# Attention with one load of keys and queries for two uses, maxima 20 scores ahead, a third half-sum buffer, and folds issued later

### What is the reference?

```python
c6 = silu(c) @ Wc + bc
sh_msa, sc_msa, g_msa, sh_mlp, sc_mlp, g_mlp = split(c6, 6)
xm = modulate(ln(x), sh_msa, sc_msa)
q = (xm @ Wq + bq).reshape(B, S, NH, DH)
k = (xm @ Wk + bk).reshape(B, S, NH, DH)
v = (xm @ Wv + bv).reshape(B, S, NH, DH)
w = softmax(einsum('bqhc,bkhc->bhqk', q / DH, k))
y = einsum('bhqk,bkhc->bqhc', w, v).reshape(B, S, H)
x = x + g_msa * (y @ Wo + bo)
xm2 = modulate(ln(x), sh_mlp, sc_mlp)
x = x + g_mlp * (gelu(xm2 @ W1 + b1) @ W2 + b2)
```

### What was edited?

Keys and queries had two copies in SBUF, one for the maxima and one for the scores, each loaded by itself. Now both uses read one: eight key buffers (two groups of four) and three query buffers. Keys of the next group are loaded in the iterations 0, 1 and 2 of a group. The maxima run 20 scores ahead in place of 12 (12 in iteration 0 at first, growing to 20), so the row of maxima comes eight scores earlier. The half sums have three buffers in place of two, and each fold is issued after the first half of the next quad's first pair sum: the fold of the halves then comes a quad later than before, and the product with ones two tiles later. The diff, cut to its core:

```diff
-LEAD, BEFORE = 12, 3
+EARLY_LEAD, LEAD, BEFORE = 12, 20, 3
...
-def maxima_spaces(sh, late):
-
-    return [*sh.space[1:3], *late.space[0:2]], [sh.space[0], late.space[2]]
+def key_spaces(sh, late):
+
+    return [*sh.space[1:3], *late.space[0:2], late.space[4]]
+
+
+def query_spaces(sh, late):
+
+    return [sh.space[0], *late.space[2:4]]
...
-                if k == NBLK - 2:
-                    sp.wait_ge(t_done, KT * (NBLK - 1))
-                    load_early(qs0, sh.q_parts, Q_PARTS, 0, next_in)
                 if k == NBLK - 1:
-                    sp.wait_ge(t_done, KT * NBLK)
-                    load_early(ks0, sh.k_parts, K_PARTS, 0, next_in)
                     sp.wait_ge(em_taken, EARLY_ROW + 1)
-                    sp.dma_start(qs0[STACK:STACK + 1, :, :].rearrange("a h n -> a (h n)").bitcast(F32),
+                    sp.dma_start(qm[0][STACK:STACK + 1, :, :].rearrange("a h n -> a (h n)").bitcast(F32),
                                  late.neg_max_row[:, :].bitcast(F32)).then_inc(next_in, 16)
...
-def due_sum(b):
+def maxima_issued(i, s):
+
+    scores = N_SC * i + s
+    return EARLY_LEAD + scores + min(scores, N_SC) * (LEAD - EARLY_LEAD) // N_SC
+
+
+def maxima_at(i, s):
+
+    return [(1 + g // N_MAX, g % N_MAX) for g in range(maxima_issued(i, s), maxima_issued(i, s + 1)) if 1 + g // N_MAX < N_IT]
+
+
+def row_at(i, s):
+
+    return i + 1 < N_IT and maxima_issued(i, s) <= N_MAX * (i + 1) + BEFORE - 1 < maxima_issued(i, s + 1)
+
+
+def due_sums(b):
 
 
 
 
 
     if b >= N_BLOCKS - 3:
-        return LAST_HALF + b - (N_BLOCKS - 3)
-    return (b - 8) // 4 if b >= 8 and b % 4 == 0 else None
+        first = LAST_HALF + b - (N_BLOCKS - 3)
+        return (first - 1, first) if first == LAST_HALF else (first,)
+    return ((b - 9) // 4,) if b >= 9 and b % 4 == 1 else ()
...
-        km_space, qm_space = maxima_spaces(sh, late)
-        km, qm = [t.parts for t in km_space], [t.parts for t in qm_space]
-        ks = [late.space[4].parts] + [sb(f"ks{c}", [STACK + 1, HPG, TOK], F32R) for c in range(1, BPB)]
-        qs = [late.space[3].parts, sb("qs1", [STACK + 1, HPG, TOK], F32R)]
+        w1_space, x_space = key_spaces(sh, late)[0:BPB], query_spaces(sh, late)[2]
+        keys = [t.parts for t in key_spaces(sh, late)] + [sb(f"keys{c}", [STACK + 1, HPG, TOK], F32R) for c in range(BPB + 1, 2 * BPB)]
+        queries = [t.parts for t in query_spaces(sh, late)]
         vs = sb("vs", [P, NKT, P])
         probs = sb("probs", [P, RING, HPG, TOK])
 
-        first_sum = sb("first_sum", [P, 4, HPG, TOK])
-        second_sum = [sb("second_sum", [P, HPG, TOK]), late.wo]
+        half_sum = [sb(f"half_sum{n}", [P, HPG, TOK]) for n in range(3)]
+        first_sum = [sb(f"first_sum{n}", [P, HPG, TOK]) for n in range(2)]
+        second_sum = [sb("second_sum0", [P, HPG, TOK]), late.wo]
...
         def first_home(c):
-            return first_sum[:, (0, 1, 2, 0)[c - LAST_QUAD] if c >= LAST_QUAD else c % 4, :, :]
+            if c >= LAST_QUAD:
+                return (half_sum[2], first_sum[0], first_sum[1], half_sum[2])[c - LAST_QUAD]
+            return half_sum[c // 2 % 3] if c % 2 == 0 else first_sum[c // 2 % 2]
 
         def second_home(c):
             if c >= LAST_QUAD:
-                return (second_sum[0][:, :, :], first_sum[:, 3, :, :], second_sum[0][:, :, :], first_sum[:, 1, :, :])[c - LAST_QUAD]
-            return second_sum[c % 2][:, :, :]
+                return (second_sum[0], half_sum[0], second_sum[0], half_sum[1])[c - LAST_QUAD]
+            return second_sum[c % 2]
...
-            def load_km(group, c):
-                load_stacked(sp, km[c], sh.k_parts, K_PARTS, group, c * TOK, km_in[c])
-
-            def load_ks(group, c):
-                load_stacked(sp, ks[c], sh.k_parts, K_PARTS, group, c * TOK, ks_in[c])
+            def load_keys(group, c):
+                u = (BPB * group + c) % (2 * BPB)
+                load_stacked(sp, keys[u], sh.k_parts, K_PARTS, group, c * TOK, key_in[u])
 
             def load_v(group, c):
                 row, col = group // G * S + c * TOK, group % G * P
                 sp.dma_start(vs[:, c * CHUNK:(c + 1) * CHUNK, :],
                              sh.v_rows[row:row + TOK, col:col + P].rearrange("(t p) n -> p t n", p=P)).then_inc(v_in[c], 16)
 
-            def load_qm(i):
-                load_stacked(sp, qm[i % 2], sh.q_parts, Q_PARTS, i // BPB, i % BPB * TOK, qm_in[i % 2])
-
-            def load_qs(i):
-                load_stacked(sp, qs[i % 2], sh.q_parts, Q_PARTS, i // BPB, i % BPB * TOK, qs_in[i % 2])
+            def load_q(i):
+                load_stacked(sp, queries[i % 3], sh.q_parts, Q_PARTS, i // BPB, i % BPB * TOK, q_in[i % 3])
 
             def load_row(i):
                 sp.wait_ge(m_taken, ring.count["row", i])
-                sp.dma_start(qs[i % 2][STACK:STACK + 1, :, :].rearrange("a h n -> a (h n)").bitcast(F32),
+                sp.dma_start(queries[i % 3][STACK:STACK + 1, :, :].rearrange("a h n -> a (h n)").bitcast(F32),
                              neg_max_row[:, :].bitcast(F32)).then_inc(row_in[i % 2], 16)
+
+            def next_v(i, c):
+                sp.wait_ge(av_done, NKT * i + CHUNK * (c + 1))
+                load_v(i // BPB + 1, c)
 
             def iteration(i):
                 group, qt = i // BPB, i % BPB
                 more_groups = group + 1 < B * G
                 if i + 2 < N_IT:
                     if i:
-                        sp.wait_ge(m_done, ring.count["max", i, N_MAX - 1])
-                    load_qm(i + 2)
-                if i + 1 < N_IT:
-                    if i:
                         sp.wait_ge(s_done, N_SC * i)
-                    load_qs(i + 1)
-                for c in range(BPB - 1 if qt == BPB - 1 else BPB):
-                    if qt == BPB - 2 and more_groups:
-                        sp.wait_ge(m_done, ring.count["max", i + 1, HPG * TT * (c + 1) - 1])
-                        load_km(group + 1, c)
-                    if qt == BPB - 1 and more_groups:
-                        sp.wait_ge(s_done, N_SC * i + HPG * CHUNK * (c + 1))
-                        load_ks(group + 1, c)
-                        sp.wait_ge(av_done, NKT * i + CHUNK * (c + 1))
-                        load_v(group + 1, c)
-                if i + 1 < N_IT:
-                    load_row(i + 1)
+                    load_q(i + 2)
+                if more_groups:
+                    for c in ((0,), (1,), (2, 3), ())[qt]:
+                        load_keys(group + 1, c)
                 if qt == BPB - 1 and more_groups:
-                    c = BPB - 1
-                    sp.wait_ge(s_done, N_SC * (i + 1))
-                    load_ks(group + 1, c)
-                    sp.wait_ge(av_done, NKT * (i + 1))
-                    load_v(group + 1, c)
-
-            load_v(0, 0)
-            for c in range(1, BPB):
-                load_ks(0, c)
+                    next_v(i, 0)
+                    next_v(i, 1)
+                load_row(i + 1)
+                if qt == BPB - 1 and more_groups:
+                    next_v(i, 2)
+                    next_v(i, 3)
+
+            for c in range(BPB):
...
-            def first_pair(c):
+            for u in range(BPB, 2 * BPB):
+                pool.memset(keys[u][STACK:STACK + 1, :, :].bitcast(F32), 1.0).then_inc(ones_row, 1)
+            pool.wait_ge(ones_row, BPB)
+
+            def first_free(c):
                 h = c // 2
-                if h >= 2 and c % 2 == 0:
-                    pool.wait_ge(d_done, h - 1)
-                if h >= 2 and c % 2 == 1:
+                if c % 2 == 0 and h >= 3:
+                    pool.wait_ge(d_done, h - 2)
+                if c % 2 == 1 and h >= 2:
                     pool.wait_ge(half_folded, 16 * (h - 1))
-                for hs in PAIR:
-                    pool.wait_ge(p_done, HPG * (4 * c + 1) + hs.stop)
-                    pool.tensor_tensor(first_home(c)[:, hs, :], probs[:, 4 * c % RING, hs, :],
-                                       probs[:, (4 * c + 1) % RING, hs, :], ALU.add).then_inc(first_ready, 1)
+
+            def first_pair(c, hs):
+                pool.wait_ge(p_done, HPG * (4 * c + 1) + hs.stop)
+                pool.tensor_tensor(first_home(c)[:, hs, :], probs[:, 4 * c % RING, hs, :],
+                                   probs[:, (4 * c + 1) % RING, hs, :], ALU.add).then_inc(first_ready, 1)
 
             def second_pair(c):
-                q = c - LAST_QUAD
-                if q == 1:
-                    pool.wait_ge(half_folded, 16 * LAST_HALF)
-                elif q > 1:
-                    pool.wait_ge(d_done, LAST_HALF + q - 1)
-                elif c >= 2:
-                    pool.wait_ge(*quad_done(c - 2))
+                if c < LAST_QUAD + 1:
+                    if c >= 2:
+                        pool.wait_ge(*quad_done(c - 2))
+                else:
+                    pool.wait_ge(d_done, LAST_HALF + (-1, 1, 0)[c - LAST_QUAD - 1])
...
             for c in range(N_QUADS):
```

(159 more changed lines are left out.)

4 lines of the change are left out of this document (1 added, 3 removed).

### Where does the old version spend its time?

One profiled execution on the slowest core, in us unless ns is written; L12 is line 12 of the kernel. 1 busy time (PEld: TensorE's weight loads), 2 busy tenths in 40 slices (PEclk: granted clock), 3 DMA queues, 4 the chain that ended last, 5 costly groups with the idle time before them and its releaser, 6 DMA issues. The chain is left out here.

```text
span 2950.9 us, 38105 instructions
## 1 busy us (share of the span) xinstructions
PE 2772.5 (94%) x13737; PEld 1798.9 (61%) x13737; DVE 1992.3 (68%) x3320; ACT 1355.8 (46%) x2537; POOL 1862.3 (63%) x1073
## 2 busy tenths in 40 slices
PE   7999998898998999898998998999699999999998
PEld 5777754454554455454454555454388888888887
DVE  5557686776777677686786777674566657656654
ACT  2222365665666566566665666666312211221211
POOL 1000287787788787787887887887455555555553
PEclk9999999999999999899999999999899999999999
DMA  6564689979979979979989989977401001101000
GB/s 229 195 191 166 175 166 203 199 155 204 198 163 205 209 160 207 193 162 204 194 169 200 196 169 205 194 158 169 157 15 43 29 15 43 43 1 43 29 15 15
DMA packets 171355, 419.58 MB, mean 142 GB/s; under 512 B 26596, under 2 KB 43552, under 8 KB 147360
## 3 DMA queue, kind: packets, MB, share of 16 engines
q0 software_dynamic: 26784, 195.05, 33.3%
q1 hardware_dynamic: 123036, 204.81, 25.5%
q10 hardware_dynamic: 21348, 17.28, 2.3%
HBM read 162.30 MB, written 58.97 MB: 75 GB/s over the span
## 5 line engine op out<-in xcount | busy, mean ns | idle before, releaser
L954 DVE TENSOR_REDUCE part_max<-m_bank 128x1 f32<-128x512 f32 x1972 | 1211.7, 681 | 440.3 <-PE m_bank L1038 439.8
L932 ACT ACTIVATE probs<-s_bank 128x512 f32<-128x512 f32 x2048 | 1043.5, 622 | 519.1 <-PE s_bank L1055 415.4
L821 POOL TENSOR_TENSOR first_sum<-probs 128x1024 f32<-128x1024 f32 x248 | 617.1, 2636 | 26.6 <-PE m_bank L1071 26.4
L1065 PE MATMUL y_bank<-probs,vs 128*32 128x512 f32 x4096 | 520.7, 628 | 0.0
L1055 PE MATMUL s_bank<-late_parts,ks 97*128 97x512 f32 x768 | 321.6, 419 | 50.1 <-ACT probs L932 49.9
L1055 PE MATMUL s_bank<-qs,ks 97*128 97x512 f32 x768 | 321.9, 422 | 40.6 <-ACT probs L932 40.6
L1428 ACT ACTIVATE h<-up_bank,vecs 128x512 f32<-128x512 f32 x128 | 88.0, 687 | 575.4 <-PE up_bank L1456 575.4
L834 POOL TENSOR_TENSOR second_sum<-probs 128x1024 f32<-128x1024 f32 x128 | 320.7, 2668 | 3.8 <-PE m_bank L1071 3.8
L834 POOL TENSOR_TENSOR wo<-probs 128x1024 f32<-128x1024 f32 x124 | 310.0, 2641 | 0.0
L1065 PEld LDWEIGHTS y_bank<-probs,vs 128*32 128x32 f32 x4096 | 110.7, 113 | 259.9 <-issue 147.6
L1055 PEld LDWEIGHTS s_bank<-late_parts,ks 97*128 97x128 f32 x768 | 147.0, 191 | 176.7 <-issue 85.8
(11 more groups left out here) (171 smaller groups left out, 4417.1 us busy)
## 6 DMA issues: line engine op xcount, KB each, us to landing
first_sum<-second_sum POOLq DMA_DIRECT2D x62, 1024.0 KB, 10.7
first_sum<-wo POOLq DMA_DIRECT2D x62, 1024.0 KB, 8.5
first_sum<-first_sum POOLq DMA_DIRECT2D x62, 1024.0 KB, 9.2
late_parts<-q_parts SPq DMA_DIRECT2D x96, 256.0 KB, 9.7
late_parts<-k_parts SPq DMA_DIRECT2D x72, 256.0 KB, 5.6
ks<-k_parts SPq DMA_DIRECT2D x72, 256.0 KB, 9.4
late_plain<-in_x SPq DMA_DIRECT2D x16, 1024.0 KB, 7.2
q_parts<-qk_out SPq DMA_DIRECT2D x32, 512.0 KB, 3.4
```

What stands on the lines that cost most here:

```text
L821: pool.tensor_tensor(first_home(c)[:, hs, :], probs[:, 4 * c % RING, hs, :], probs[:, (4 * c + 1) % RING, hs, :], ALU.add).then_inc(first_ ...
L932: act.activation(probs[:, tile % RING, h, :], s_bank[(HPG * tile + h) % 3][:, :], ACT.Exp).then_inc(p_done, 1)
L954: v.tensor_reduce(part_max[:, i % 2, hs, c:c + 1], m_bank[ring.bank["max", i, n]][:, :], AX.X, ALU.max).then_inc(m_taken, 1)
L1065: last = pe.matmul(y_bank[h * DH:(h + 1) * DH, :], vs[:, t, h * DH:(h + 1) * DH], probs[:, tile % RING, h, :], start=(t == 0), stop=(t == ...
```

### How long did it take before?

| What | Value |
|---|---|
| time, median of 3 runs | 2947.96 us (2946.68 to 2952.16) |
| the profiled execution: its time, its span | 2952.66 us, 2950.9 us |
| mean granted clock of TensorE over the span | 0.971 |
| busy: PE, DVE, ACT, POOL | 2772.5, 1992.3, 1355.8, 1862.3 us |
| DMA traffic | 419.58 MB |
| DMA share of the window 400 to 2000 us (attention) | 0.88 to 0.92 |
| folds, median from issue to landing | 10.7, 8.5, 9.2 us (62 of each kind) |

### Did it help?

New time over old: 0.9448, so faster.

The changed kernel takes 2786.97 us (median of 4 runs, 2784.07 to 2788.77) against 2950.06 us for the kernel before in the same comparison: a ratio of 0.9448, 95% interval 0.9432 to 0.9464, or 163 us less.

The account below looks back on a forecast made before the run. TensorE was taken to bound the attention; iterations falling from about 54 to 49 to 49.5 us were to save 140 to 170 us over 31 iterations, other stages changing a few us, giving 2795 us, range 2768 to 2850.

Parts of the forecast that it names:

- TensorE bounds the attention and loses time by waits and by its clock: Attention: TensorE sets the time; it idles 116 us (92.2 for ScalarE, 23.7 without a releaser) and its granted clock sinks.
- The clock was put at some 65 us: TensorE in the attention: granted clock falls from 1.00 to 0.91 between stretches, some 65 us in all.
- The chain runs from the landing of a quad fold through GpSimd, the ring and ScalarE to TensorE: GpSimd idles 7.73 us before a half fold, delaying the pair sum that frees ScalarE's slots; TensorE waits 92.2 us for ScalarE.
- The third buffer takes away a wait: Half sums on GpSimd: a third half buffer removes the wait for the ones-products; no size given.
- Half the key and query traffic makes the folds land sooner: Key and query loads: one load in place of two removes half that traffic, so folds land sooner; no size given.
- The row of maxima, eight scores earlier, ends the waits at iteration starts: Iteration starts: the row comes some 6 us earlier, which should end the 23.7 us of waits read as its DMA.
- An iteration comes to 49 to 49.5 us, 140 to 170 us in all: Attention: mean iteration falls from about 54 us to 49 to 49.5; over 31 iterations 140 to 170 us.
- The few late folds that were allowed for: Attention: a few folds still landing late, included in the forecast iteration of 49 to 49.5 us; no size of their own.
- GpSimd, put at under 45 us an iteration: Attention: GpSimd's pair sums of 5 us and issues of 0.6 us stay under 45 us an iteration, so TensorE stays the bound.
- The case against, half folds that land after the product that reads them: Later-issued half folds miss their ones-product: 62 waits of 3 us cost 186 us, about 2970 us; chance of slower 0.05.

### Why was the prediction right, and the step of it that missed?

The prediction was 2795 us with a range of 2768 to 2850 us; the kernel took 2786.97 us, 163 us less than before. The main cause of the gain is the later moment at which GpSimd issues its folds, the accumulating DMAs that add pair sums to quads and quads to halves. With everything else of the change in place and the folds issued as early as before, the kernel took 2912.54 us, so the late issue is worth 126 of the 163 us on top of the other parts. With the third half buffer and the late product with ones undone as well it took 2919.34 us, so these two are worth 7 us as long as the folds go early. Single loads, their places and the lead of 20 are worth another 25 us (2944.73 to 2919.34 us). The three make 158 us by medians from separate comparisons, and all 163 by the ratios to the kernel before that was timed beside each. No run has the late issue with two half buffers, or with the old loads in their old places, so whether the late issue brings its 126 us without the other parts is not shown.

**TensorE bounds the attention and loses time by waits and by its clock.** Right. Its waits were put at 116 us, and its idle time fell by 116 us (178.4 to 62.2 us). The clock was put at some 65 us; the same 13,737 instructions took 50 us less busy time, at a mean granted clock of 0.991 in place of 0.971.

**The chain runs from the landing of a quad fold through GpSimd, the ring and ScalarE to TensorE.** Right: the fold of the halves waits for the quad fold, the pair sum behind it frees slots of the ring of tiles, ScalarE writes into these, and TensorE waits for ScalarE. With only the moment of issue put back, TensorE waited 81.5 us for ScalarE, with the whole fold part undone 91.1 us, with late folds 2.5 us. With the fold part undone the half fold followed its quad fold after a median of 8.0 us, with one 5 us pair sum in between, and GpSimd stood idle for 198.7 us in all right ahead of half folds. With late folds the median is 13.0 us, filled with pair sums, and this idle time is 23.6 us.

**The third buffer takes away a wait.** A small term by itself: 7 us at most, together with the late product. Before, GpSimd waited 26.4 us for the product that frees a half buffer, and with single loads and the fold part undone only 4.0 us; most of its waiting was for the operand of the half fold.

**Half the key and query traffic makes the folds land sooner.** Half right. With the single loads and the old order the median landings fell from 10.7, 8.5 and 9.2 us (the two kinds of quad fold, then the half fold) to 8.5, 7.4 and 7.7 us. In the kernel after they were 13.5, 9.8 and 7.4 us. The half fold and a quad fold are now issued 0.6 us apart, and the quad fold, which goes second, is the one that takes 13.5 us. It costs GpSimd 6.3 us in 7 waits, as the new order leaves it a quad's time. The Trainium skill says on its page "DMA: Bandwidth & Descriptors", section "Queues, rings and completion order", that each DMA engine takes turns, packet by packet, between the queues that have work for it. By that, loads on one queue lengthen folds on another, which agrees with the fall of the medians when the loads were halved.

**The row of maxima, eight scores earlier, ends the waits at iteration starts.** The step that missed. The waits (23.7 us) did end, and they were for this row, as predicted: before, the first score of an iteration started 0.09 us after the row had landed wherever such a wait stood. But the lead is not what ended them: with the maxima only 12 ahead, as before, the kernel took 2782.06 us and had no such wait. The row now mostly travels without loads of keys and queries right ahead of it or behind it, and its median landing fell from 6.7 us to 1.8 us with the lead of 12. So the landings point to the change in the loads, which the prediction counted only for the folds. With the old fold order the 23.7 us stayed away too, and they account for nearly all of the 25 us above. Whether the lead alone would have ended them as well no run shows.

**An iteration comes to 49 to 49.5 us, 140 to 170 us in all.** The iteration is nearly right, the sum is not: 49 to 49.5 us in place of 54 over 31 iterations gives 140 to 155 us, that is 2793 to 2808 us, and the predicted 2795 us lies at the fast end of it. The iteration came to 48.9 us from 54.0 (the first to the last score over 32 iterations), 165 us in all: beyond the 155 that its range of iterations gives, and inside the stated 140 to 170 by luck of that slip. The few late folds that were allowed for do not reach TensorE. In the middle of the stage mostly 304 or 305 matmuls in 54 us make 48.3 us for the 273 of an iteration, the rate of the fastest stretches before. GpSimd, put at under 45 us an iteration, was busy for 48.0 us of 54, or some 43 us an iteration, so TensorE stayed the bound.

**The case against, half folds that land after the product that reads them.** It did not come: no such wait stands in the profile after. (Its price was added up wrongly as well: 62 waits of 3 us on top of 2795 us make 2981 us before any loss of clock, not 2970.) It does come with slower folds. With the bytes of the old loads put back as extra copies of 16 partitions, the folds took 13 to 19 us by the medians, the product with ones waited 13.8 us, GpSimd waited 222 us for its folds, and the kernel took 3137.39 us. Late queries and rows had the larger share of TensorE's waits in that, so how much of the old traffic the new order bears is not settled. With each load made twice, the second after the first had landed, it took 3020.13 us, of which 191 us are waits for queries that came late by this chain; through the ring TensorE waited only 4.2 us.

### What carries over to other kernels?

When an engine waits for a transfer that it issued itself, first look at the time between the issue and the wait, and move the waiting step behind the next piece of work: here 126 us came from the order of the instructions on one engine, without less work or faster transfers, in a kernel that had the buffer for it. A wait that a small ring passes on to the engine that sets the pace costs that engine more than it waits: with the folds early TensorE waited 79 us longer for ScalarE and its granted clock was 0.975 in place of 0.991, and the kernel took 126 us longer. And look at what travels just ahead of a small, urgent transfer and just behind it before giving it more lead: here its median landing fell from 6.7 to 1.8 us when the loads around it were moved.

### What did the runs show of the hardware that was not expected?

- How a load is cut can matter far more than its bytes. Extra copies of 31 partitions each brought the kernel to 4492 us, nearly the same bytes at the same points of the kernel as copies of 16 partitions to 3137 us. In whole loads of 32 partitions, placed elsewhere, it took 3020 us.
- Two accumulating DMAs of 1 MB issued 0.6 us apart by one engine share the time unequally: the first took 7.4 us by the median, the second 13.5 us. In the same kernel the folds issued by themselves took 9.8 us, and with the old order, at the same bytes in a longer time, all three kinds took 7.4 to 8.5 us.
- The record of a pair sum of GpSimd lasts 2.37 us by the median after idle time, but 2.70 us right behind one fold issue and 3.04 us right behind two, while the next instruction starts after the usual 2.3 to 2.4 us: the records overlap, and the stage's rate does not suffer.
